# Feed-forward chunks 3 to 10 of a two-layer kernel as seven half-size products

### What is the reference?

```python
gate = jax.nn.silu(jnp.einsum('bsh,ih->bsi', hidden_states, w_gate) + b_gate)
up = jnp.einsum('bsh,ih->bsi', hidden_states, w_up) + b_up
return jnp.einsum('bsi,hi->bsh', gate * up, w_down) + b_down
```

### What was edited?

Gate and up of the two halves of tokens are a product of two matrices of two by two blocks: the weights (rows gate and up; columns input 0 to 255 and 256 to 511, called a11, a12, a21, a22) and x (the same inputs; token halves 0 and 1). From chunk 3 on, the four blocks of the result come from seven block products instead of eight, by the scheme of Strassen in Winograd's form. Each of the seven (`half_product`) runs over two blocks of 128 inputs, so 6 matmuls of 512 columns, into one of three banks: X (0), Y (1), Z (2). Below, P1 to P7 are the seven in their order.

- Four sums of x blocks ("twists") are made once, in chunks 0 to 2: eight VectorE operations of 1024 columns, four ScalarE copies for the high parts, four more VectorE operations for the low parts.
- Per chunk, GpSimd forms four combinations of weight blocks (256 columns each, `combine`); ScalarE and GpSimd split two of them in the place of a21 and of gate/up, and three blocks more (512 and 256 columns).
- Per chunk, ScalarE copies P1 out of PSUM; P4 is then added onto P1 in bank X, P5 and P2 in bank Y with sums taken by VectorE between, P6 onto Y, P7 onto Z. VectorE makes seven operations instead of two; two of them write PSUM in place, and so does the second SiLU.
- Of the eight down batches of the chunk before, two stand between P5 and P6, six after P7; VectorE's adds follow them, with the second half's hidden rows behind the third add.
- ScalarE and GpSimd split the down weights after the hidden rows, not before.
- Semaphore counts follow (`seq_seven`, `seq_p4`, `sums_of`).

```diff
-def product(pe, out, w, x, start, stop):
-
-    pe.matmul(out, w[1], x[0], start=start, stop=False)
-    pe.matmul(out, w[0], x[1], start=False, stop=False)
-    return pe.matmul(out, w[0], x[0], start=False, stop=stop)
+def product(pe, out, w, x, start, stop, adds=False):
+
+    pe.matmul(out, w[1], x[0], start=start, stop=False, skip_group_check=adds)
+    pe.matmul(out, w[0], x[1], start=False, stop=False, skip_group_check=adds)
+    return pe.matmul(out, w[0], x[0], start=False, stop=stop, skip_group_check=adds)
...
+        with ExitStack() as same_place:
+            plain = [sb(same_place, f"f_plain{n}", [P, 2, HALF]) for n in range(1, 5)]
+        low_part = [sb(ctx, f"f_twist{n}_lo", [P, 2, HALF], F32R) for n in range(1, 5)]
+        high_part = [sb(ctx, f"f_twist{n}_hi", [P, 2, HALF], F32R) for n in range(1, 5)]
+        twist = list(zip(high_part, low_part))
+        more = [pair(ctx, f"f_more{par}", [P, 2 * P]) for par in range(2)]
+        more_raw = sb(ctx, "f_more_raw", [P, 2, 2 * P])
+        first_sum, second_sum = core.normed[:, 0, :], core.normed[:, 1, :]
+        third_sum = sb(ctx, "f_third_sum", [P, HALF])
+
...
-            return 12 * c + 8 + n if not isinstance(c, int) or c < FULL else 12 * c + 4 + n
+            if isinstance(c, int) and c < SEVEN_FROM - 1:
+                return 12 * c + 8 + n
+            if isinstance(c, int) and c == FULL:
+                return seq_seven(FULL + 1, n)
+            return seq_seven(c + 1, 5 + n if n < between(c + 1) else 7 + n)
...
+            def half_product(m, bank, w, x, adds=False):
+                for k in range(2):
+                    mm = product(pe, banks[0:m, bank, :], [s[:, k * m:(k + 1) * m] for s in w], [s[:, k, :] for s in x],
+                                 k == 0 and not adds, k == 1, adds)
+                mm.then_inc(proj_ready, 1)
+
+            def seven(c, par, turn):
+                m = rows(c)
+                w = [[s[:, n * 2 * m:(n + 1) * 2 * m] for s in gu[par]] for n in range(4)]
+                a11, a12, s1, a22 = w
+                s3, s2 = ([s[:, D + n * 2 * m:D + (n + 1) * 2 * m] for s in dn[par]] for n in range(2))
+                s4 = [s[:, 0:2 * m] for s in more[par]]
+                b11, b21, b22 = ([quarter(s, k, t) for s in xT] for k, t in ((0, 0), (1, 0), (1, 1)))
+                t1, t2, t3, t4 = twist
+
+                pe.wait_ge(gu_hi, c + 1)
+                pe.wait_ge(gu_lo, c + 1)
+                pe.wait_ge(gate_ready, 2 * c - 1)
+                half_product(m, X, a11, b11)
+                pe.wait_ge(gate_ready, 2 * c)
+                pe.wait_ge(hidden_ready, 2 * c - 1)
+                pe.wait_ge(twist_lo, 2)
+                half_product(m, Y, s2, t2)
+                pe.wait_ge(hidden_ready, 2 * c)
+                half_product(m, Z, s1, t1)
+                pe.wait_ge(copied, c - 2)
+                half_product(m, X, a12, b21, True)
+                pe.wait_ge(twist_lo, 3)
+                pe.wait_ge(sums, sums_of(c, 1))
+                half_product(m, Y, s3, t3, True)
+                down(c - 1, 1 - par, range(0, between(c)))
+                pe.wait_ge(twist_lo, 4)
+                pe.wait_ge(sums, sums_of(c, 2))
+                half_product(m, Y, a22, t4, True)
+                pe.wait_ge(sums, sums_of(c, 3))
+                half_product(m, Z, s4, b22, True)
+                down(c - 1, 1 - par, range(between(c), B))
...
             first()
             body(1, 1, 0)
-            loop_rest(pe, body)
+            body(2, 0, 1)
+            loop_rest(pe, seven)
...
                 if not isinstance(c, int) or c >= 2:
-                    act.wait_ge(proj_ready, seq_gu(c - 2, 3) + 1)
-                nc.scalar.copy(gu[par][0][:, 0:2 * DC * m], gu_raw[par][:, 0:2 * DC * m]).then_inc(gu_hi, 1)
+                    act.wait_ge(proj_ready, seq_last_gate(c - 2) + 1)
+                if is_seven(c):
+                    act.wait_ge(w_steps, 4 * c - 10)
+                    nc.scalar.copy(gu[par][0][:, 0:n], gu_raw[par][:, 0:n])
+                    act.wait_ge(w_steps, 4 * c - 9)
+                    nc.scalar.copy(dn[par][0][:, D:D + 4 * m], d_raw[par][:, D:D + 4 * m])
+                    act.wait_ge(w_steps, 4 * c - 8)
+                    nc.scalar.copy(more[par][0][:, 0:2 * m], more_raw[:, par, 0:2 * m]).then_inc(gu_hi, 1)
+                else:
+                    nc.scalar.copy(gu[par][0][:, 0:n], gu_raw[par][:, 0:n]).then_inc(gu_hi, 1)
...
                     cut = slice(half * HALF, (half + 1) * HALF)
+                    if c == 2 and half == 0:
+                        twist_high(2, 6)
+                    if c == 2 and half == 1:
+                        twist_high(4, 8)
                     act.wait_ge(proj_ready, seq_gu(c, half) + 1)
...
+                hid_high(c, par, 0)
+                hid_high(c, par, 1)
+                if c == 1:
+                    twist_high(1, 4)
+                    twist_high(3, 5)
+                if c:
+                    down_weights(c + 1, 1 - par, turn + par)
+
+            def seven(c, par, turn):
+                m = rows(c)
+                act.wait_ge(hidden_ready, 2 * c - 1)
+                act.wait_ge(proj_ready, seq_seven(c, 0) + 1)
+                nc.scalar.copy(first_sum[0:m, :], banks[0:m, X, :]).then_inc(copied, 1)
+                act.wait_ge(bias_in[par], DMA * (turn + 1))
+                act.wait_ge(proj_ready, seq_seven(c, 3) + 1)
+                nc.scalar.activation(gate[0:m, par, 0:HALF], banks[0:m, X, :], ACT.Silu, bias=bias[0:m, par, 0:1])\
+                    .then_inc(gate_ready, 1)
+                if not isinstance(c, int) or c < FULL:
+                    weights(c + 1, 1 - par, turn + par)
+                hid_high(c, par, 0)
+                act.wait_ge(sums, sums_of(c, 5))
+                nc.scalar.activation(banks[0:m, Z, :], banks[0:m, Z, :], ACT.Silu, bias=bias[0:m, par, 0:1])\
+                    .then_inc(gate_ready, 1)
+                hid_high(c, par, 1)
+                if not isinstance(c, int) or c < FULL:
+                    down_weights(c + 1, 1 - par, turn + par)
...
+            body(0, 0, 0)
+            body(1, 1, 0)
+            body(2, 0, 1)
+            loop_rest(act, seven)
...
+            def summed(n, k, t):
+
+                dve.tensor_tensor(plain[n - 1][:, :, :], f32(quarter(xT[0], k, t)), f32(quarter(xT[1], k, t)),
+                                  ALU.add).then_inc(twist_steps, 1)
+
+            def difference(n, of, less, step):
+                dve.wait_ge(twist_steps, step)
+                dve.tensor_tensor(plain[n - 1][:, :, :], plain[of - 1][:, :, :], plain[less - 1][:, :, :], ALU.subtract)                    .then_inc(twist_steps, 1)
+
+            def twist_low(n, hi):
+                dve.wait_ge(twist_hi, hi)
+                dve.tensor_tensor(twist[n - 1][1][:, :, :], plain[n - 1][:, :, :], f32(twist[n - 1][0][:, :, :]),
+                                  ALU.subtract).then_inc(twist_lo, 1)
+
+            def seven(c, par, turn):
+                m = rows(c)
+                up_bias = bias[0:m, par, 1:2]
+                x, y, z = (banks[0:m, n, :] for n in (X, Y, Z))
+                hidden0, hidden1 = hidden[0:m, par, 0:HALF], hidden[0:m, par, HALF:]
+
+                dve.wait_ge(copied, c - 2)
+                dve.wait_ge(proj_ready, seq_seven(c, 1) + 1)
+                dve.tensor_tensor(second_sum[0:m, :], y, first_sum[0:m, :], ALU.add).then_inc(sums, 1)
+                dve.wait_ge(proj_ready, seq_seven(c, 4) + 1)
+                dve.tensor_tensor(third_sum[0:m, :], y, first_sum[0:m, :], ALU.add).then_inc(sums, 1)
+                dve.wait_ge(bias_in[par], DMA * (turn + 1))
+                dve.wait_ge(hid_lo, 2 * c - 2)
+                dve.wait_ge(sums, sums_of(c, 2))
+                dve.scalar_tensor_tensor(hidden1, z, up_bias, third_sum[0:m, :], ALU.add, ALU.add).then_inc(sums, 1)
+                for b in range(between(c)):
+                    down_batch(c - 1, b)
+                dve.wait_ge(proj_ready, seq_p4(c) + 1)
+                dve.scalar_tensor_tensor(y, y, up_bias, first_sum[0:m, :], ALU.add, ALU.add).then_inc(sums, 1)
+                dve.wait_ge(gate_ready, 2 * c + 1)
+                dve.wait_ge(sums, sums_of(c, 4))
+                dve.tensor_tensor(hidden0, y, gate[0:m, par, 0:HALF], ALU.mult).then_inc(hidden_ready, 1)
+                dve.wait_ge(proj_ready, seq_p4(c) + 2)
+                dve.tensor_tensor(z, z, second_sum[0:m, :], ALU.add).then_inc(sums, 1)
+                down_batch(c - 1, between(c))
+                dve.wait_ge(gate_ready, 2 * c + 2)
+                dve.tensor_tensor(hidden1, z, hidden1, ALU.mult).then_inc(hidden_ready, 1)
+                for b in range(between(c) + 1, B):
+                    down_batch(c - 1, b)
...
             body(0, 0, 0)
+            dve.wait_ge(before.norm.lo_ready, B)
+            summed(1, 0, 0)
+            summed(3, 0, 1)
+            summed(2, 1, 1)
+            difference(1, 3, 1, 2)
```

(111 more changed lines are left out.)

8 lines of the change are left out of this document (3 added, 5 removed).

### Where does the old version spend its time?

One profiled execution on the slowest core, in us unless ns is written; L12 is line 12 of the kernel. 1 busy time (PEld: TensorE's weight loads), 2 busy tenths in 40 slices (PEclk: granted clock), 3 DMA queues, 4 the chain that ended last, 5 costly groups with the idle time before them and its releaser, 6 DMA issues.

```text
span 1675.6 us, 25806 instructions
## 1 busy us (share of the span) xinstructions
PE 1663.7 (99%) x9496; PEld 1444.9 (86%) x9496; DVE 868.6 (52%) x1436; ACT 666.8 (40%) x1795; POOL 688.6 (41%) x505
## 2 busy tenths in 40 slices
PE   9999999999999999999999999999999999999999
PEld 8888888988888888888978887888888888888887
DVE  6543344344443344443463343876656755665775
ACT  7432233222332233222342212565546555554553
POOL 4622343324432243224435333645435544443445
PEclk9999999999999999999999999999999999999999
DMA  6110110111010110101001111011010110000011
GB/s 209 54 54 28 53 53 25 47 34 53 27 51 28 53 53 25 53 28 53 20 20 51 50 47 60 19 58 38 32 39 32 45 51 30 28 32 26 26 51 51
DMA packets 31331, 74.98 MB, mean 45 GB/s; under 512 B 5824, under 2 KB 10560, under 8 KB 31264
## 3 DMA queue, kind: packets, MB, share of 16 engines
q1 hardware_dynamic: 31264, 74.10, 12.9%
HBM read 71.99 MB, written 2.10 MB: 44 GB/s over the span
## 4 chain that ended last, share of the span: by engine, by line
PE 95%; DVE 2%; POOL 1%; ACT 1%; issue 1%; DMA 0%; SPq 0%; DVEq 0%; ACTq 0%; POOLq 0%
PE banks L55 27%; PE banks L57 27%; PE banks L56 27%; PE banks L475 3%; PE banks L1573 3%; PE banks L458 3%; PE banks L467 2%; PE banks L1580 1%; PE banks L207 0%; DVE resid L1292 0%; DMA rawB<-in_x_wB 0%; POOL rstd L179 0%; DVE stats L166 0%; PE banks L521 0%; DVE resid L830 0%
## 5 line engine op out<-in xcount | busy, mean ns | idle before, releaser
L960 POOL TENSOR_TENSOR x_probs<-x_probs,x_inv 128x512 f32<-128x512 f32 x64 | 66.7, 1042 | 447.1 <-DVE x_inv L798 447.1
L2037 POOL TENSOR_TENSOR g_swapped<-g_swapped,rawB 128x512 f32<-128x512 f32 x80 | 103.3, 1294 | 171.7 <-ACT g_swapped L1718 171.6
L639 ACT COPY x_pT<-banks 128x512 f32<-128x512 f32 x64 | 37.5, 587 | 334.6 <-PE banks L467 334.6
L55 PE MATMUL banks<-wtV_hi,cT_lo 128*128 128x256 f32 x512 | 145.2, 284 | 0.0
L57 PE MATMUL banks<-wtV_hi,cT_hi 128*128 128x256 f32 x512 | 144.9, 283 | 0.0
L56 PE MATMUL banks<-wtV_lo,cT_hi 128*128 128x256 f32 x512 | 144.9, 283 | 0.0
L806 DVE COPY x_k<-banks 128x512 f32<-128x512 f32 x60 | 41.5, 692 | 135.7 <-PE banks L57 135.7
L806 DVE COPY x_v<-banks 128x512 f32<-128x512 f32 x60 | 41.5, 692 | 127.9 <-PE banks L57 127.9
L55 PE MATMUL banks<-wtV_hi,g_att_lo 128*128 128x512 f32 x256 | 105.3, 411 | 0.0
L830 DVE TENSOR_TENSOR resid<-banks,resid 128x512 f32<-128x512 f32 x128 | 84.1, 686 | 39.6 <-PE banks L57 39.5
L631 ACT ACTIVATE x_probs<-x_probs,x_top 128x128 f32<-128x128 f32 x256 | 99.2, 390 | 12.1 <-DVE x_top L789 12.1
(11 more groups left out here) (243 smaller groups left out, 4921.5 us busy)
## 6 DMA issues: line engine op xcount, KB each, us to landing
rawV<-in_x_wV SPq DMA_DIRECT2D x16, 512.0 KB, 3.4
rawO<-in_x_wO SPq DMA_DIRECT2D x16, 512.0 KB, 3.9
rawO<-in_g_wQ SPq DMA_DIRECT2D x16, 512.0 KB, 3.5
rawV<-in_g_wO SPq DMA_DIRECT2D x16, 512.0 KB, 3.5
rawA<-in_x_wA SPq DMA_DIRECT2D x15, 512.0 KB, 4.6
rawB<-in_x_wB SPq DMA_DIRECT2D x15, 512.0 KB, 3.5
rawA<-in_f_gu SPq DMA_DIRECT2D x5, 512.0 KB, 3.7
rawB<-in_f_gu SPq DMA_DIRECT2D x5, 512.0 KB, 3.4
```

Source lines behind the costliest of these rows:

```text
L55: pe.matmul(out, w[1], x[0], start=start, stop=False)
L960: pool.tensor_tensor(probs[:, part, :], probs[:, part, :], rows, ALU.mult).then_inc(probs_ready, 1)
L2037: pool.tensor_tensor(part, part, sin[:, :].unsqueeze(1).to_broadcast([P, HB, P]), ALU.mult)\
```

### How long did it take before?

| | us |
|---|---|
| median of three runs | 1677.63 |
| the profiled execution | 1677.39 |
| its span, first to last instruction | 1675.6 |
| TensorE busy in the span | 1663.7 |
| VectorE, ScalarE, GpSimd busy | 868.6, 666.8, 688.6 |
| one feed-forward chunk (of those in the loop) | 16.48 |

### What was predicted before the run?

TensorE, busy for 99% of the span, was taken as the bound: 10.92 us saved, less 1.7 at the entry and 0.55 at the end, gives 8.7 us and 1668.9 us, range 1666.6 to 1673.4.

### Faster or slower?

New time over old: 0.9959, so close to no change.

The changed kernel takes 1670.11 us (median of five runs, 1669.62 to 1672.87), the kernel before, timed beside it, 1677.63: a ratio of 0.9959, 95% interval 0.9946 to 0.9972. That is 7.5 us less, where 8.7 were forecast. The profiled execution is the slowest of the five (1672.87). It loses 1.8 us ahead of the change: the last block of x is turned for the stage at 886.71, in the trace of before at 884.94. Most of that is clock: from 10.25 to 13.66 us the granted clock stood at its lower level (0.50, 1.2 GHz), after TensorE had stood idle for 1.24 and 0.42 us, and the matmuls in it came 0.42 to 0.43 us apart instead of 0.23. The trace of before has no such stretch there. Behind the change it loses another 1.1 us (621.36 to the span's end against 620.26).

The account below looks back on a forecast made before the run.

Parts of the forecast that it names:

- Gross saving: TensorE in chunks 3 to 10: 42 matmuls instead of 48 save 10.92 us, before waits are taken off.
- the second bound: Pitch of a six-matmul product at 0.2329 us, as in down matmuls, instead of 0.2269; would cost 2.0 us.
- The entry: Chunk 0's fifth down batch: VectorE and GpSimd take turns, row additions end at 903.0, TensorE loses 1.7 us.
- The end: First batch of the last down step: VectorE's adds come later, TensorE waits 0.9 us instead of 0.34, 0.55 more.
- No wait in a steady chunk: TensorE never waits in steady chunks; P6 hidden by 0.3 us, batch 7 by 0.2, next weights 2.4 spare.
- The closing chain: Chunk's end, from up sum through SiLU and second hidden to batch 3's add: hidden by 0.2 us before batch 7.
- the rival of 1684.1: PSUM-to-PSUM operations take twice as long, the closing chain sets the pace, 15.2 us more: slower, chance 0.07.
- No holding at the entry: Rival: VectorE and GpSimd don't hold each other at the entry, 1.7 us less, 1667.2 us; chance 0.14.
- Small waits with the slower pitch: Rival: 0.3 us of waits in every chunk plus the slower pitch (2.0 us), 1673.3 us; chance 0.22.
- GpSimd's combinations at 1.30: Rival: 256-column combinations take 1.30 each, 0.35 us more a chunk, entry costs 5.8: 1675.8 us; chance 0.07.
- The page's pitch: Skill page's N/2.4 + 2.5 ns, 216 ns for 512 columns against the trace's 227; would make the sum 0.5 us higher.

Follow-up runs that it names:

- the two kernels with the pad: An unused tile of 32 bytes per partition ahead of the stages' tiles: 1659.93 us in the changed kernel (0.9898), 1668.63 in the kernel before (0.9948).

### Why was the prediction right, and which step missed?

- **Gross saving, the step that missed.** Forecast 10.92; measured 7 x 1.13 + 1.40 (9.73 us for chunk 10's products instead of 11.13) = 9.3. The prediction named 0.2269 and 0.2329 as bounds of the pitch and took the first, because "the operands and the shape are those of gate/up". The shape is, the operands are not: four of the seven products move a twist, and P7's weights lie in f_more. These tiles lie 32 bytes past a multiple of 64, like the hidden halves of the down batches, whose row stood beside it in the earlier trace rows, and that place set the pitch. The 1.6 us missing are most of the 2.0 that the second bound was priced at. What was measured adds up: 9.3 - 1.61 - 0.36 = 7.3, against 7.37. The entry and the end were forecast 0.3 us too dear together; by that luck the total is off by 1.2 and not by 1.6.
- **The same sum with the tiles in the other place.** It comes out term by term, between the two kernels with the pad: 10.91 gross (7 x 1.36 + 1.39), 1.69 at the entry (chunk 0's down matmuls 7.13 instead of 5.44), 0.48 at the end (chunk 9's 6.28 instead of 5.80), 8.74 in all against 8.7.
- **No wait in a steady chunk**: right. P6 had 0.45 us to spare (third sum done at 980.16, 0.06 for the way, start at 980.67) where 0.3 was forecast. The closing chain, feared in the rival of 1684.1, costs nothing: 0.66 to 0.76 for each in-place operation, and not double.
- **The entry**: mechanism right, 1.61 against 1.7; row additions over at 904.74, which is 902.97 on the clock of the trace before (903.0 forecast).
- **The end**: 0.36 against 0.55; right in kind.
- **The rivals.** No holding at the entry: refuted by the 2.17 us. Small waits with the slower pitch: the pitch came, the waits did not. GpSimd's combinations at 1.30: they take 0.74 in a steady chunk.
- **The page's pitch.** The Trainium skill, "TensorE: Matmul & The Clock Gate", section "Back-to-back issue gap", gives 216 ns for 512 columns by its formula for a single matmul, and about 131 ns sustained beside weight loads. The trace has 226.7 with both operands well placed and 233.3 otherwise. The measurement decides. By the formula the prediction's saving would have been 0.5 us smaller, and so its time, not its sum, 0.5 higher.

### What carries over to other kernels?

When a kernel bound by TensorE shows two pitches for one shape, look for what differs between the operands, the addresses of their tiles included, before taking the better one for a new product. Here 32 unused bytes were worth more than the change: 9.0 us without it, 10.2 with it. A wait for another engine belongs right ahead of the instruction that needs it: put earlier, it held two sums that did not, and 1.27 us of TensorE's time.

### What did the runs show of the hardware?

At full granted clock (1.00), a 512-column matmul in a run of well placed ones follows the last after 226.7 ns, and after 233.3 ns when one of its operands starts 32 bytes past a multiple of 64. Well placed groups of six between badly placed ones have 226.7 to 232 ns. The products of chunk 10 stay at 228 to 235 ns in either place. VectorE's operations with two SBUF inputs and GpSimd's took turns, one each: 1.22 became 2.17 us and 1.30 became 2.27. From the end of VectorE's third sum to TensorE's next matmul it took 0.06 us (981.43 to 981.49).
